# Relation products of a graph network in two column passes, with the edge gather beside the second

### What does this kernel compute?

```
xn   = layernorm(x)                                  # 1250 x 768
seg  = edge_type * n + dst
agg  = segment_sum(xn[src], seg, 34 * n)             # 34 x 1250 x 768
cnt  = segment_sum(ones, seg, 34 * n)
mean = agg / max(cnt, 1)
h1   = einsum('rni,rio->no', mean, W_rel) + xn @ W_root + b_rgcn
xw   = h1 @ W_gcn
deg  = segment_sum(ones, dst, n) + 1;  dinv = rsqrt(deg)
out  = segment_sum(xw[src] * (dinv[src] * dinv[dst]), dst, n) + xw * dinv**2 + b_gcn
x    = x + out + mix(xn);  x = x + ffn(layernorm(x))
```

### What was edited?

The relation products run in two passes over the output columns: first columns 0 to 511 for all 34 relations and W_root, then columns 512 to 767 (two row tiles to a group), then the mixing weight. While the second pass runs, the 512-column rows of the first are gathered and summed; the 256-column rows of the second are gathered beside the products of the mixing weight and after them. The weight 1/cnt of an edge is fetched from DRAM by an indirect DMA, and not made on TensorE; the gathered rows are multiplied by it and split into high and low parts, and the sums are made of these. The norm, the transposes, the sorting and the products lie in one block without barriers, the norm first; edges are sorted into 20 cells (destination tile and half of the sources) and not 10, and the counts leave for DRAM and come back before the propagation.

```diff
-NREL = R + 2
-EB = 128
-G = 2
+EB, G = 128, 2
 SBE = EB * G
-NSB = 2 * math.ceil((E // SBE + T) / 2)
-NSB = 4 * math.ceil(NSB / 4)
+NH = N // 2
+NC = 2 * T
+NSB = (E + NC * (SBE - 1)) // SBE
 NB = NSB * G
-PAIRS, PT = NREL // 2, 2 * T
-COUNT_PAIRS = math.ceil(NSB / PT)
-NSBP = COUNT_PAIRS * PT + 1
-NBP = NSBP * G
+CW = 660
+HW = CW // 2
+CA, CB = 512, 256
+NA, NBU = R + 1, R + 1
+UNITS = NA + NBU + 2
 FLY = 8
-COUNT_FROM = PAIRS - 1 - COUNT_PAIRS
-assert NSBP >= NSB + 3
...
-    "y": (NREL * N, D),
-    "table": (EB * NBP, 4),
+    "ya": (R * N, CA),
+    "yb": (R * N, CB),
+    "ra": (N, CA),
+    "rb": (N, CB),
+    "w": (N, D),
+    "table": (EB * NB, 5),
+    "inv": (N * R, 1),
+    "count": (NT, NC * HW),
...
+    def unit_of(u):
+        if u < NA:
+            return (rel_weights[u] if u < R else chunked(a["L0_gnn_W_root"]))[:, :, 0:CA]
+        if u < NA + NBU:
+            v = u - NA
+            return (rel_weights[v] if v < R else chunked(a["L0_gnn_W_root"]))[:, :, CA:D]
+        v = u - NA - NBU
+        return chunked(a["L0_mix_w_qkv"])[:, :, 0:CA] if v == 0 else chunked(a["L0_mix_w_qkv"])[:, :, CA:D]
+    def wide_unit(u):
+        return u < NA or u == NA + NBU
+    def groups_of(u):
+        return T if wide_unit(u) else T // 2
+    starts = [sum(groups_of(v) for v in range(u)) for u in range(UNITS + 1)]
+    place_of = [(u, j) for u in range(UNITS) for j in range(groups_of(u))]
+    GROUPS, GA, GB = starts[UNITS], starts[NA], starts[NA + NBU]
+    YS, YP, WP = 4, 3, 3
...
+    COUNT_AT, COUNT_END = 178, GA - 3
+    SUM_AT, SUM_END = GA + 7, GB - 3
+    def count_group(c):
+        return COUNT_AT + c * (COUNT_END - COUNT_AT) // NSB
+    def sum_group(c):
+        return SUM_AT + c * (SUM_END - SUM_AT) // NSB
+    def tail_group(c):
+        return GB + c * (GROUPS - GB) // NSB
...
+    SL, HS = 8, 2
+    yg = [sbl(f"yg{s}", [EB, CA]) for s in range(SL)]
+    yh = [sbl(f"yh{s}", [EB, G, CA], F32R) for s in range(HS)]
+    yl = [sbl(f"yl{s}", [EB, G, CA], F32R) for s in range(HS)]
+    sel = [sbl(f"sel{s}", [EB, G, NT], F32R) for s in range(HS)]
...
+            ORDER_AT = 14
...
+                def rows_high(c, cn):
+                    for i in range(G):
+                        b, n = c * G + i, (0 if cn == CA else NB) + c * G + i
+                        if cn == CA:
+                            act.wait_ge(vg[b % SL], 16 * (b // SL + 1))
+                        act.wait_ge(gl[n % SL], 16 * (n // SL + 1))
+                        if i == 0 and n // G >= HS:
+                            act.wait_ge(gm, n // G - HS + 1)
+                        nc.scalar.activation(yh[n // G % HS][:, i, 0:cn], yg[n % SL][:, 0:cn], ACT.Copy,
+                                             scale=vals[:, b:b + 1]).then_inc(gh, 1)
...
+                def rows(g):
+                    u, j = place_of[g]
+                    s = u % 2
+                    if j == 0:
+                        pe.wait_ge(wlo, u + 1)
+                    if g >= YP:
+                        pe.wait_ge(ev, g - YP + 1)
+                    tiles = [(j, 0, CA)] if wide_unit(u) else [(2 * j, 0, CB), (2 * j + 1, CB, CB)]
+                    for t, c0, cn in tiles:
+                        if u == 0:
+                            pe.wait_ge(lo, 2 * (t + 1))
+                        cols = slice(t * NT, (t + 1) * NT)
+                        for k in range(KC):
+                            last = split_mm([psum[0:NT, g % YP, c0:c0 + cn]], ath[:, k, cols], atl[:, k, cols],
+                                            [(wh[s][:, k, 0:cn], wl[s][:, k, 0:cn])], k == 0, k == KC - 1)
+                    last.then_inc(mm, 1)
...
+                def sums(c, cn):
+                    n = c if cn == CA else NSB + c
+                    s = n % HS
+                    pe.wait_ge(gp, n + 1)
+                    if n >= WP:
+                        pe.wait_ge(ga, n - WP + 1)
+                    for i in range(G):
+                        for m, rows in enumerate((yh, yl)):
+                            last = nc.tensor.matmul(psum[0:NT, 3 + n % WP, 0:cn], sel[s][:, i, :], rows[s][:, i, 0:cn],
+                                                    start=(i == 0 and m == 0), stop=(i == G - 1 and m == 1))
+                    last.then_inc(gm, 1)
+                pe.wait_ge(idn, 1)
+                transposes(0)
+                transposes(1)
+                for g in range(GROUPS):
+                    if 2 * g + 3 < T:
+                        transposes(2 * g + 2)
+                        transposes(2 * g + 3)
+                    if g == ORDER_AT:
+                        pe.wait_ge(tt, 1)
+                        pe.wait_ge(pfx, 1)
+                        nc.tensor.matmul(psum[0:NT, 3, 0:NC], prefix[:, :], total[:, :], start=True, stop=True)
+                        nc.tensor.matmul(psum[0:NT, 3, NC:2 * NC], ones[0:NT, 0:NT], total[:, :], start=True, stop=True).then_inc(px, 1)
+                    rows(g)
+                    for c in counted[g]:
+                        count_edges(c)
+                    for c in summed[g]:
+                        sums(c, CA)
+                    for c in tailed[g]:
+                        sums(c, CB)
...
+                nc.gpsimd.dma_start(table[:, :, :], tab_rows).then_inc(tl, 16)
+                pool.wait_ge(iv, 1)
+                pool.nop(nofuse=True)
+                nc.gpsimd.dma_start(scr["inv"].rearrange("(t p r) a -> p t (r a)", t=T, p=NT), inv_count[:, :, :]).then_inc(ivs, 16)
+                nc.gpsimd.dma_start(scr["count"].bitcast(U16), count[:, :, :].rearrange("p c n -> p (c n)")).then_inc(cst, 16)
+                for s, n in enumerate(stored(GA)):
+                    pool.wait_ge(yst[s], n)
+                pool.nop(nofuse=True)
+                nc.gpsimd.dma_start(acc_a, tiled(scr["ra"])).then_inc(al, 16)
+                pool.wait_ge(ivs, 16)
+                pool.wait_ge(cst, 16)
+                pool.nop(nofuse=True)
+                def fetch_weight(b):
+                    pool.indirect_dma_start(out=vals[:, b:b + 1], out_offset=None, in_=scr["inv"],
+                                            in_offset=bass.IndirectOffsetOnAxis(table[:, b, 4:5].bitcast(U32), 0)).then_inc(vg[b % SL], 16)
+                def fetch_rows(n):
+                    b, cn = n % NB, (CA if n < NB else CB)
+                    if n >= SL:
+                        pool.wait_ge(gp, (n - SL) // G + 1)
+                        pool.nop(nofuse=True)
+                    if n < NB:
+                        fetch_weight(b)
+                    pool.indirect_dma_start(out=yg[n % SL][:, 0:cn], out_offset=None, in_=scr["ya"] if n < NB else scr["yb"],
+                                            in_offset=bass.IndirectOffsetOnAxis(table[:, b, 0:1].bitcast(U32), 0)).then_inc(gl[n % SL], 16)
+                for n in range(NB):
+                    fetch_rows(n)
+                for s, n in enumerate(stored(GB)):
+                    pool.wait_ge(yst[s], n)
+                pool.nop(nofuse=True)
+                nc.gpsimd.dma_start(acc_b, tiled(scr["rb"])).then_inc(al, 16)
+                for n in range(NB, 2 * NB):
+                    fetch_rows(n)
...
+                def prepare_rows(c, cn):
+                    n = c if cn == CA else NSB + c
+                    s = n % HS
+                    for i in range(G):
+                        b = c * G + i
+                        if i == 0 and n >= HS:
+                            dve.wait_ge(gm, n - HS + 1)
+                        nc.vector.tensor_scalar(sel[s][:, i, :], iota16[:, 0:NT], table[:, b, 2:3], None, ALU.is_equal)
+                        dve.wait_ge(gh, n * G + i + 1)
+                        ins = nc.vector.scalar_tensor_tensor(yl[s][:, i, 0:cn], yg[(n * G + i) % SL][:, 0:cn], vals[:, b:b + 1],
+                                                             yh[s][:, i, 0:cn].bitcast(F32), ALU.mult, ALU.subtract)
+                    ins.then_inc(gp, 1)
+                def add_rows(c, cn):
+                    n = c if cn == CA else NSB + c
+                    v = dve.value_load(tile_of[0:1, c:c + 1], min_val=0, max_val=T - 1)
+                    o = (acc_a if cn == CA else acc_b)[:, bass.ds(v, 1), :].rearrange("p a c -> p (a c)")
+                    dve.wait_ge(gm, n + 1)
+                    nc.vector.tensor_tensor(o, o, psum[0:NT, 3 + n % WP, 0:cn], ALU.add).then_inc(ga, 1)
+                    dve.wait_ge(ga, n + 1)
...
+                for g in range(starts[3] + 1, GROUPS):
+                    u, j = place_of[g]
+                    if j == 1 and u + 1 < UNITS:
+                        weights_low(u + 1)
+                    for c in counted[g]:
+                        if c == 0:
+                            dve.wait_ge(tl, 16)
+                            onehots(0)
...
+                    for c in summed[g]:
+                        if c == 0:
+                            dve.wait_ge(cst, 16)
+                            begin(acc_a, 1, slice(0, CA))
```

(237 more changed lines are left out.)

463 lines of the change are left out of this document (115 added, 348 removed).

### What does the profiler show before the change?

How to read it: one execution, slowest core, us unless ns; L and a number is a source line. 1 busy time by engine, 2 the same in 40 slices (tenths; PEclk the granted TensorE clock), 3 DMA queues, 4 the chain that set the end, 5 groups by cost and what they waited for, 6 DMA issues and landing times. The chain is left out here.

```text
span 4453.4 us, 57646 instructions
## 1 busy us (share of the span) xinstructions
PE 3971.7 (89%) x21016; PEld 3529.3 (79%) x21016; DVE 1659.7 (37%) x3189; ACT 762.5 (17%) x1129; POOL 838.2 (19%) x1033
## 2 busy tenths in 40 slices
PE   3999999999999999999999959999989582889746
PEld 2999999999999999999999935454559572887635
DVE  6000000000545454545454034444443576214353
ACT  3112112121111111111111111111111110123201
POOL 2888830000000000000000045555530000000000
PEclk9999999999999999999999979999999785989868
DMA  3334432333222222222222246666641022111212
GB/s 96 95 96 105 104 102 86 104 103 106 72 73 94 73 95 73 95 74 94 74 94 76 80 147 201 198 202 197 202 137 39 1 89 82 41 47 42 59 40 94
DMA packets 147805, 432.13 MB, mean 97 GB/s; under 512 B 24274, under 2 KB 31561, under 8 KB 147679
## 3 DMA queue, kind: packets, MB, share of 16 engines
q1 hardware_dynamic: 109599, 294.27, 20.3%
q0 software_dynamic: 38080, 136.33, 11.3%
HBM read 275.17 MB, written 155.01 MB: 97 GB/s over the span
## 5 line engine op out<-in xcount | busy, mean ns | idle before, releaser
L143 PE MATMUL psum<-r_wh,ath 128*125 128x384 f32 x4320 | 1487.0, 344 | 3.5 <-PEq L646 3.5
L144 PE MATMUL psum<-r_wl,ath 128*125 128x384 f32 x4320 | 1458.9, 338 | 0.0
L146 PE MATMUL psum<-r_wh,atl 128*125 128x384 f32 x4320 | 1107.9, 337 | 0.0
L143 PEld LDWEIGHTS psum<-r_wh,ath 128*125 128x125 f32 x4320 | 802.1, 186 | 13.1 <-PEq L646 3.7
L144 PEld LDWEIGHTS psum<-r_wl,ath 128*125 128x125 f32 x4320 | 800.8, 185 | 0.0
L146 PEld LDWEIGHTS psum<-r_wh,atl 128*125 128x125 f32 x4320 | 780.1, 185 | 0.1
L578 ACT ACTIVATE ys<-psum 125x768 f32<-125x768 f32 x360 | 291.4, 809 | 1861.6 <-PE psum L146 1855.7
L779 PE MATMUL psum<-yg,g_sel 128*125 128x384 f32 x1376 | 525.4, 511 | 22.6 <-DMA yg<-scratch_y,row 18.0
L595 DVE TENSOR_TENSOR r_wl<-r_raw,r_wh 128x4608 fp32r<-128x4608 f32 x35 | 173.5, 4959 | 903.7 <-ACT r_wh L582 901.3
L618 DVE TENSOR_TENSOR count<-count,psum 125x1284 f32 x180 | 268.4, 1491 | 570.4 <-PE psum L654 570.1
L681 POOL DMA_INDIRECT scratch_table<-records x330 | 421.4, 1277 | 184.8 <-issue 170.7
(11 more groups left out here) (342 smaller groups left out, 3388.5 us busy)
## 6 DMA issues: line engine op xcount, KB each, us to landing
scratch_y<-ys SPq DMA_DIRECT2D x360, 375.0 KB
r_raw<-in_L_gnn_W_rel SPq DMA_DIRECT2D x34, 2304.0 KB, 12.0
room<-scratch_y SPq DMA_DIRECT2D x2, 3750.0 KB
yg<-scratch_y,row POOLq DMA_INDIRECT x344, 4.3
scratch_table<-records POOLq DMA_INDIRECT x330, 4.5
xs<-in_x SPq DMA_DIRECT2D x5, 750.0 KB
room<-in_x SPq DMA_DIRECT2D x10, 375.0 KB
scratch_x<-room SPq DMA_DIRECT2D x10, 375.0 KB
```

Source lines behind the costliest of these rows:

```text
L143: nc.tensor.matmul(o, lh, rh, start=start, stop=False)
L144: nc.tensor.matmul(o, lh, rl, start=False, stop=False)
L146: last = nc.tensor.matmul(o, ll, rh, start=False, stop=stop)
```

### What were the times without the change?

| | us or share |
|---|---|
| median of three runs | 4457.63 |
| profiled execution | 4455.14 |
| its span | 4453.4 |
| TensorE busy | 3971.7 (89%) |
| weight loads of TensorE | 3529.3 (79%) |
| VectorE | 1659.7 (37%) |
| GpSimd | 838.2 (19%) |
| ScalarE | 762.5 (17%) |
| mean granted clock of TensorE | 0.944 |

### What was expected?

TensorE bounds the first pass, GpSimd and TensorE nearly tie in the second, GpSimd paces the tail: 50 + 1,540 + 1,000 + 525, about 3,115 us, plus 15, some 190 less than before's 3,320; predicted 4275 us, range 4160 to 4420.

### Faster or slower?

Run time went down by 2.8%.

The changed kernel takes 4330.65 us (median of four runs, 4327.02 to 4333.94) where the kernel before takes 4457.26: a ratio of 0.9715, 95% interval 0.9698 to 0.9732, or 127 us less. The profiled execution took 4333.94 us. The time lies inside the forecast range, 56 us above the forecast.

A forecast was written before the change was run, and what follows sets the result against it.

The forecast's parts named there:

- 50 us of start: Ahead of the products: the norm alone stands there, 50 us.
- 1540 for the first pass: First pass: 6,300 products of 512 columns, 1,430 us, plus counting, 110 us; the 330 scatters, 590 us, lie under it.
- 1000 for the second: Second pass: products 790 us plus sums 165, GpSimd 905; both near 950, with coupling 1,000.
- 525 for the tail: Tail: 362 gathers of 256 columns, 525 us, with the mix products under them.
- 15 of hand-over: Added to the sum of start, two passes and tail: 15 us of hand-over.
- the feared 340 us: Second pass, rival: a product costs its weight load, 0.18 us, not its columns; 340 us more, kernel about 4,610; a sixth.
- GpSimd and TensorE nearly tie in the second pass: Second pass: TensorE's products 790 us and sums 165, against GpSimd's 905; both near 950.
- A 512-column product: First pass: one product estimated at 0.23 us, from 0.17 for 384 columns plus 128 more columns; 1,430 us for 6,300.
- 2.5 us per block of the second pass: Second pass: GpSimd needs two issues of 0.97 us and a wait per block; 905 us for 362 blocks.
- coupling: Second pass: allowance that takes the pass from near 950 us for either engine to 1,000.
- A gather of the tail: Tail: one issue and a wait for 256 columns, about 1.45 us; 525 us for 362.
- the old counts at 1.25 us: Kernel before: edge counts of one block cost 1.25 us; 12,960 products and 180 blocks give 2,480 us.

### Why the forecast held in range and sign, and where its sum failed

**The main cause.** The gain of 127 us (121 between the two profiled executions) is cheaper edge counting, about 100 us, and products that begin 32 us earlier (at 56 us, not 88), less 17 us that the gather costs more in its new place. Sorting the edges also by source half makes the count of 256 edges four matmuls of 330 columns where it was six of 428; a group of products with a count became 0.56 us longer, not 1.11, some 180 times. With each count made twice the changed kernel took 4437 us, 20 under the 4457 of before; the old kernel with half of its counting matmuls left out took 4362. The early start is read from the two timelines and was not isolated.

**The gather beside the second pass pays for itself and no more.** Before, it added 735 us behind the products; now it adds 752: 285 in the second pass, which lasts 1028 us where its products need 743, and 467 in the tail (what follows the second pass), which lasts 530 us with 63 of mixing products in it. The second pass goes at GpSimd's pace: 28 us go by until the rows are stored and the first fetch is issued, GpSimd stalls 19 us behind the load of the accumulator, and its 362 blocks of 128 edges take 982 us. The sums, 166 us of TensorE (724 matmuls at 0.23 us), fit beside that. Two passes need two row gathers and a weight fetch per block, 2.71 and 1.30 us of GpSimd where one gather took 1.94. With the sums put behind the products that they ran beside, the kernel took 4923 us, 593 more: the gather then adds 1345 us, 610 more than before, and the overlap buys back all but 17 of them.

**Point by point.** The forecast said 50 us of start, then 1540 for the first pass, 1000 for the second, 525 for the tail and 15 of hand-over. Measured: 56, 1574, 1028 and 530, and in the last stand 14 us from the last gather to the load of W_gcn. The errors are 6, 34, 28 and, for the tail with its hand-over, -10 us: 58 together; the time was 56 us off. Three of its mechanisms held: weight loads are no floor (the 256-column products follow at 0.118 us, so the feared 340 us did not come), GpSimd and TensorE nearly tie in the second pass (without the weight fetch the kernel takes 4280 us, 51 less, and TensorE is 95% busy in the pass), and the tail goes at GpSimd's pace. Its sum failed in these terms:

- A 512-column product was put at 0.227 us (1,430 us for 6,300), which is the 0.17 of a 384-column product in proportion to the columns. It takes 0.232 (4.18 us a group of 18), 33 us more in all. The 0.17 was too round: 36 products of 384 columns took 6.30 us, 0.175 each, and a third more than that is 0.233. The forecast's own 2,480 us for the old kernel's 12,960 products and 180 counts needs 0.174; with the 0.17 that it states the sum is 2,428.
- GpSimd was put at 2.5 us per block of the second pass, 905 us for 362. It took 2.71, 982 us: an issue averaged 1.05 us there, not 0.97. The 50 us or so that the forecast added for coupling covered part of this.
- The waits at the head of each gather had no term. The first fetch of the second pass is issued 28 us after the last group of the first, since GpSimd waits for all stores, and the load of the accumulator then stalls GpSimd for 19 us; in the tail the same waits are 33 and 11 us.
- A gather of the tail was put at 1.45 us, 525 us for 362. It took 1.30, 471 us. That the tail came so near the forecast is luck: the two waits at its head and the hand-over fill what the gathers left.

The forecast's saving was 190 us where the two profiles show 120: the new part ended 58 us later than forecast, and the old one 12 earlier (3,308 and not 3,320), among other things because the forecast took the old counts at 1.25 us (the span of the six matmuls) where they lengthened a group by 1.11. What it did not do is split the saving by cause; its terms gave the overlap a net gain of some 60 us that it does not have (747 us for the old gather, about 690 for the new, against 735 and 752 measured).

**Columns and time.** In the first pass 512-column products stand 232 ns apart at a granted clock of 1.00, the 2.4 GHz level. The Trainium skill's page "TensorE: Matmul & The Clock Gate", section "Wait — 56ns, not 53.3ns?", gives 215.7 ns between 512-column matmuls at that level. The trace differs, and the measurement decides: with the page's figure the first pass would be estimated 100 us too short.

### What carries over to other kernels?

Work that moves under a bound engine has to be priced again in its new form: here two passes made three GpSimd issues of one, and 590 us of overlap bought nothing net. The smaller savings do not need it: the old kernel with half of its counting matmuls left out took 96 us less, and with row numbers read straight from the table, without GpSimd's copy, 56 us less. If the two add up, which no run tested, the old order of work is at an estimated 4305 us, under the 4331 of the changed kernel. Divide the measured gain by stages before it is credited to the headline of a change; a small cost on the path (half a microsecond of counting, 181 times) was most of this one. Work queued in order on an engine stops everything behind it: with half of the tail's gathers left out, 6 us of mixing products at a time stopped the sums, and the kernel won 78 us (4253) and not the 165 expected, which no average of busy time shows.

### What did the runs show of the hardware that was not expected?

An indirect issue costs GpSimd 0.94 us and 0.30 to the next, whatever its width (4 bytes of weight, or 1, 2 or 3 KB a row, the last in the old kernel with row numbers read straight from the table). In the second pass it averaged 1.05 us, and single ones reached 2.39. Timeline of the changed kernel there (GpSimd, and the VectorE instruction beside the slow issue, which splits weights):

```profile
2098.97 0.94 POOL L694 DMA_INDIRECT edge_weights<-scratch_inv,table  x1 [0.30 <-issue]
...
2101.45 1.76 DVE L733 TENSOR_TENSOR r_wl<-r_raw,r_wh 128x1536 fp32r<-128x1536 f32 x1
2101.94 2.08 POOL L694 DMA_INDIRECT edge_weights<-scratch_inv,table  x1 [0.30 <-issue]
```

From 1690 to 2640 us, the 62 issues that overlap such a weight split averaged 1.52 us, and the 172 that overlap no VectorE instruction 0.94, at most 0.96. In the kernel with the sums moved behind the second pass, the issues from 2500 to 3200 us, with no weight split beside them, averaged 0.96 us. The Trainium skill's page "SBUF — State Buffer", section "SBUF: two separate sides", says that a VectorE operation with two SBUF inputs and a GpSimd operation that reads SBUF shut each other out for the whole instruction. The trace agrees in where the slow issues lie (the split has two SBUF inputs, and an issue takes its row numbers from a table in SBUF), but no run here isolated it.

TensorE's granted clock averaged 0.60 between 2700 and 3000 us, where it was busy for 174 of 300 us and waited between sums; the 512-column products there first stand 0.43 us apart, the 1.2 GHz level, against 0.23 in the first pass, and regain 0.23 in the middle of a mixing group. In the old gather, with TensorE busy for 385 of 400 us, it was 1.00.
